# Lone first layers for chunks 4 and 5, full-width lone squares, and another output stage

### What does this kernel compute?

```python
e = stack([tbl_f[ids[:, f]] for f in range(39)], axis=1)          # 512 x 39 x 16
z0 = einsum('bid,bjd->bdij', e, e).reshape(B, 16, 39 * 39)
cur0 = relu(einsum('bdk,kl->bld', z0, W0))                        # 128 maps
next_h, direct0 = split(cur0, 2, axis=1)                          # 64 and 64
z1 = einsum('bid,bjd->bdij', e, next_h).reshape(B, 16, 39 * 64)
cur1 = relu(einsum('bdk,kl->bld', z1, W1))                        # 128 maps
z = sum(concat([direct0, cur1], axis=1), axis=-1)                 # 512 x 192
h = concat([z, dense_ctx], axis=1)                                # 512 x 208
h = maximum(h @ W_top1 + b_top1, 0.0)                             # 512
h = maximum(h @ W_top2 + b_top2, 0.0)                             # 256
y = h @ W_top3                                                    # 512 x 1
```

### What was edited?

Chunks 4 and 5 are now loaded alone and run their first layers alone; pairs begin with chunks 6 and 7. GpSimd issues the block of the squares first in a pair's load. VectorE waits for a chunk's blocks one by one in every chunk. A lone chunk's squares are multiplied on all 128 rows, with weights that are zero in the second half (one more weight tile). The first 492 outputs are now weighted by VectorE and summed over partitions by one matmul with ones. For the last 20 samples the second dense layer is computed with samples on partitions, its bias added by a matmul issued earlier; VectorE applies the maximum, the weights and the sum in one instruction, and a 32 x 32 transpose turns the column into a row. The output goes out in two stores.

```diff
+JOINT = 6
...
-TILES0 = SQUARES + 1
+TILES0 = SQUARES + 2
 TILES1 = POS * HB
 
 
-BEHIND = [(1,), (2,), (3,)] + [(c + 1, c + 2) if c % 2 else () for c in range(PICKED - 1, CH - 2)] + [(CH - 1,), ()]
+BEHIND = ([(c + 1,) for c in range(JOINT - 1)]
+          + [(c + 1, c + 2) if c % 2 else () for c in range(JOINT - 1, CH - 2)] + [(CH - 1,), ()])
 L0_AT = [5, 0, 3, 4] + [3] * (CH - 4)
 AHEAD = 4
+
+LOADS = [(PICKED,), (PICKED + 1,)] + [(c, c + 1) for c in range(JOINT, CH - 1, 2)] + [(CH - 1,)]
+FIRST_SQUARES = (POS - 1, *range(POS - 1))
+LOAD_OF = {c: n for n, load in enumerate(LOADS) for c in load}
...
+        def slot_of(c):
+            return c // 2 % XS
+
+        def loaded_of(c):
+            return 16 * sum(1 for load in LOADS if load[0] <= c and slot_of(load[0]) == slot_of(c))
+
+        def row_at(c):
+            return sum(WIDTHS[n] for n in LOADS[LOAD_OF[c]] if n < c)
...
+            sp.wait_ge(rows_set, 1)
+            sp.dma_start(b2_row_sb[0:1, :], b2_row).then_inc(mlp_in, 16)
+            sp.dma_start(wt3_row_sb[:, :], wt3_row.broadcast_to([LAST, H2])).then_inc(mlp_in, 16)
             for c in range(PICKED, CH):
                 sp.wait_ge(gathered[c % ES], gathered_of(c))
-                rows = x_pair[c // 2][:, pair_at(c):pair_at(c) + WIDTHS[c]]
+                rows = x_rows[LOAD_OF[c]][:, row_at(c):row_at(c) + WIDTHS[c]]
...
-            sp.wait_ge(y_ready, len(COLS))
-            sp.dma_start(out, y_sb[:, :]).then_inc(stored, 16)
-            sp.wait_ge(stored, 16)
+            sp.wait_ge(y_ready, 1)
+            sp.dma_start(out[:, 0:LATE], y_sb[:, :]).then_inc(stored, 16)
+            sp.wait_ge(late_turned, 1)
+            sp.dma_start(out[:, LATE:], y_row[0:1, 0:LAST]).then_inc(stored, 16)
+            sp.wait_ge(stored, 32)
...
-            def load_pair(m):
-                chunks = range(2 * m, min(2 * m + 2, CH))
-                for c in chunks:
+            def load(n):
+                first = LOADS[n][0]
+                for c in LOADS[n]:
                     pool.wait_ge(x_stored[c % ES], stored_of(c))
-                pool.wait_ge(prod_ready, unit1(2 * (m - XS) + 1, U1 - 1) + 1)
-                for a in range(POS):
+                if first // 2 >= XS:
+                    pool.wait_ge(prod_ready, unit1((first // 2 - XS) * 2 + 1, U1 - 1) + 1)
+                at = pair_at(first)
+                for a in FIRST_SQUARES if len(LOADS[n]) > 1 else range(POS):
                     pool.indirect_dma_start(
-                        out=x[:, m % XS, a, 0:sum(WIDTHS[c] for c in chunks)], out_offset=None,
-                        in_=x_pair[m][0:F, :],
+                        out=x[:, slot_of(first), a, at:at + sum(WIDTHS[c] for c in LOADS[n])], out_offset=None,
+                        in_=x_rows[n][0:F, :],
                         in_offset=bass.IndirectOffsetOnAxis(ap=index_sb[:, a:a + 1], axis=0),
-                    ).then_inc(x_in[m % XS][a], 16)
+                    ).then_inc(x_in[slot_of(first)][a], 16)
...
-            for c in range(1, PICKED + 2):
+            for c in range(1, PICKED + 1):
                 gather(c, 0, GATHERS[c])
-            gather(PICKED + 2, 0, AHEAD)
+            gather(PICKED + 1, 0, AHEAD)
             pool.wait_ge(index_in, 16)
-            for m in range(PICKED // 2, (CH + 1) // 2):
-                load_pair(m)
-                for c in (2 * m + 2, 2 * m + 3):
-                    if c < CH:
-                        gather(c, AHEAD if c % 2 == 0 else 0, GATHERS[c])
-                if 2 * m + 4 < CH:
-                    gather(2 * m + 4, 0, AHEAD)
+
+            for n in range(len(LOADS)):
+                load(n)
+                if n + 1 < len(LOADS):
+                    for c in LOADS[n + 1]:
+                        gather(c, AHEAD if c == LOADS[n + 1][0] else 0, GATHERS[c])
+                if n + 2 < len(LOADS):
+                    gather(LOADS[n + 2][0], 0, AHEAD)
...
-                        ins = nc.tensor.matmul(acc0[c % 2][:, 0:WIDTHS[c]], w0_sum[half_of(c), SQUARES, :],
-                                               prod[half_of(c), u % RING, 0, 0:WIDTHS[c]],
+                        rows = half_of(c) if both else slice(0, P)
+                        tile = SQUARES if both else SQUARES + 1
+                        ins = nc.tensor.matmul(acc0[c % 2][:, 0:WIDTHS[c]], w0_sum[rows, tile, :],
+                                               prod[rows, u % RING, 0, 0:WIDTHS[c]],
...
-            def mlp_y(part):
-                lo, hi = COLS[part]
-                for m in range(M2):
-                    pe.wait_ge(h2_ready, part * M2 + m + 1)
-                    ins = nc.tensor.matmul(y_ps[0:1, lo:hi], wt3_sb[:, m:m + 1], h2_sb[:, m, lo:hi],
-                                           start=(m == 0), stop=(m == M2 - 1))
-                ins.then_inc(y_mm, 1)
+            def mlp_y():
+                pe.wait_ge(rows_set, 2)
+                pe.wait_ge(weighted_ready, 1)
+                nc.tensor.matmul(y_ps[0:1, 0:LATE], ones[:, :], weighted[:, 1, :],
+                                 start=True, stop=True).then_inc(y_mm, 1)
...
+                            mlp_h2()
                         if k == Y_AT:
                             pe.wait_ge(cur1_ready, CH - 1)
-                            mlp_y(0)
+                            mlp_y()
+                            pe.wait_ge(rows_set, 4)
+                            pe.wait_ge(h2_ready, M2)
+                            nc.tensor.matmul(late_ps[0:LAST, 0:H2], one_row[:, :], b2_row_sb[:, :],
+                                             start=True, stop=False)
                         if k == H1_DIRECT_AT:
                             pe.wait_ge(h1_ready, M1)
                             mlp_h1(1, 0)
             mlp_h1(1, 1)
-            pe.wait_ge(h2_ready, M2)
-            mlp_h2(1)
-            pe.wait_ge(y_ready, 1)
-            mlp_y(1)
+            for k in range(M1):
+                pe.wait_ge(h1_ready, M1 + k + 1)
+                ins = nc.tensor.matmul(late_ps[0:LAST, 0:H2], h1_sb[:, k, LATE:], wt2_sb[:, k, :],
+                                       start=False, stop=(k == M1 - 1))
+            ins.then_inc(late_mm, 1)
...
+                if part:
+                    return
...
-                elif c % 2 == 0:
-                    dve.wait_ge(x_in[c // 2 % XS][a], loaded_of(c // 2))
+                else:
+                    dve.wait_ge(x_in[slot_of(c)][a], loaded_of(c))
...
-                    rest = x_at(c)[half_of(c), REST, :]
-                    ins = nc.vector.tensor_tensor(prod[half_of(c), u % RING, 0, 0:WIDTHS[c]], rest, rest, ALU.mult)
+                    rows = half_of(c) if len(group) > 1 else slice(0, P)
+                    rest = x_at(c)[rows, REST, :]
+                    ins = nc.vector.tensor_tensor(prod[rows, u % RING, 0, 0:WIDTHS[c]], rest, rest, ALU.mult)
...
+            nc.vector.memset(b2_row_sb[:, :], 0.0).then_inc(rows_set, 1)
+            nc.vector.memset(ones[:, :], 1.0).then_inc(rows_set, 1)
+            nc.vector.memset(one_row[:, :], 0.0).then_inc(rows_set, 1)
+            nc.vector.memset(y_column[:, :], 0.0)
+            dve.wait_ge(rows_set, 3)
+            nc.vector.memset(one_row[0:1, :], 1.0).then_inc(rows_set, 1)
...
+            dve.wait_ge(h2_ready, M2)
+            nc.vector.tensor_scalar(weighted[:, 0, :], h2_sb[:, 0, 0:LATE], wt3_sb[:, 0:1], None,
+                                    ALU.mult).then_inc(first_weighted, 1)
+            dve.wait_ge(first_weighted, 1)
+            nc.vector.scalar_tensor_tensor(weighted[:, 1, :], h2_sb[:, 1, 0:LATE], wt3_sb[:, 1:2],
+                                           weighted[:, 0, :], ALU.mult, ALU.add).then_inc(weighted_ready, 1)
             sum_cur1(CH - 1)
+            dve.wait_ge(late_mm, 1)
+            nc.vector.scalar_tensor_tensor(late_sb[:, :], late_ps[0:LAST, 0:H2], 0.0, wt3_row_sb[:, :],
+                                           ALU.max, ALU.mult, accum_out=y_column[0:LAST, 0:1]
+                                           ).then_inc(late_done, 1)
+            dve.wait_ge(late_done, 1)
+            nc.vector.transpose(y_row[:, :], y_column[:, :]).then_inc(late_turned, 1)
...
+                if p < HALF:
+                    ij[p, SQUARES + 1] = i * F + i
```

More of the change, by code:

```diff
@@ L81, with tower @@
 COLS = [(0, LATE), (LATE, B)]
+LAST = SIZES[-1]
+SQ = 32
 H1_AT, H2_AT, Y_AT, H1_DIRECT_AT = 4, 6, 8, 9
-def tower(nc, ids, table_starts, x_index, x_row, h_row, row_key, dense_t, table, w0a, w0b, w1, wt1, b1, wt2, b2, wt3, out):
+def tower(nc, ids, table_starts, x_index, x_row, h_row, row_key, dense_t, table, w0a, w0b, w1, wt1, b1, wt2, b2, wt3, b2_row, wt3_row, out):
     with ExitStack() as ctx:
@@ L117, in tower @@
         e = sb("e", [P, ES, max(GATHERS) * D])
-        x_pair = [nc.dram_tensor(f"x_pair{m}", [FR, sum(WIDTHS[2 * m:2 * m + 2])], F32, kind="Internal").ap()
-                  if 2 * m >= PICKED else None for m in range((CH + 1) // 2)]
```

(47 more changed lines are left out.)

### Where does the old version spend its time?

The page is one execution under the profiler, slowest core; times in us unless marked ns, Lnnn a source line. Parts: engine busy times, 40 slices in busy tenths (PEclk is TensorE's granted clock), DMA queues, the critical chain, the costliest instruction groups (busy, mean ns, idle before and its releaser), DMA issues.

```text
span 427.2 us, 3177 instructions
## 1 busy us (share of the span) xinstructions
PE 419.7 (98%) x1140; PEld 202.7 (47%) x1140; DVE 289.3 (68%) x280; ACT 39.1 (9%) x73; POOL 260.4 (61%) x204
## 2 busy tenths in 40 slices
PE   8999999998999999999999999999999999999997
PEld 3675646543444444444444444444444444454555
DVE  3237485675887777777787778787777778766500
ACT  1231201100010000000000010000000000000122
POOL 5778888887886888688868887788866006000000
PEclk9999999999999999999999999999999999999999
DMA  4721451066375435650567056623564057003000
GB/s 136 187 66 17 88 97 16 5 122 232 50 135 133 156 37 100 144 191 13 105 110 246 13 97 105 192 72 54 102 160 157 9 95 173 0 2 61 0 1 2
DMA packets 24183, 39.28 MB, mean 92 GB/s; under 512 B 6330, under 2 KB 13158, under 8 KB 24039
## 3 DMA queue, kind: packets, MB, share of 16 engines
q10 hardware_dynamic: 9648, 17.19, 21.8%
q0 software_dynamic: 9776, 17.90, 14.8%
q1 hardware_dynamic: 4742, 3.99, 3.5%
HBM read 21.86 MB, written 1.01 MB: 54 GB/s over the span
## 4 chain that ended last, share of the span: by engine, by line
PE 74%; POOL 17%; issue 5%; DMA 2%; DVE 0%; ACT 0%; DVEq 0%; POOLq 0%
PE acc L355 53%; POOL e L278 16%; PE acc L326 16%; PE acc L377 2%; PE h_ps L367 2%; PE acc L335 2%; DMA x<-x_pair,index_sb 2%; POOL x L289 1%; DMA starts_sb<-table_starts 1%; PE acc L386 0%; POOL rows_sb L297 0%; DVE prod L552 0%; DVE zin_b L585 0%; ACT cur L486 0%; ACT h_sb L497 0%
## 5 line engine op out<-in xcount | busy, mean ns | idle before, releaser
L355 PE MATMUL acc<-prod,w_sb 128*128 128x512 f32 (+3 forms) x680 | 277.8, 568 | 0.5 <-DVE prod L572 0.5
L572 DVE TENSOR_TENSOR prod<-x,h 128x1024 f32<-128x1024 f32 (+3 forms) x170 | 196.7, 1161 | 69.8 <-PE acc L355 51.9
L278 POOL DMA_INDIRECT e<-table,rows_sb x163 | 209.0, 1282 | 49.6 <-issue 47.8
L355 PEld LDWEIGHTS acc<-prod,w_sb 128*128 128x128 f32 x680 | 128.7, 190 | 148.5 <-issue 142.2
L326 PE MATMUL acc<-prod,w_sum 128*128 128x512 f32 (+3 forms) x204 | 85.1, 572 | 1.5 <-ACT x L505 1.3
L540 DVE TENSOR_TENSOR prod<-x 128x1024 f32<-128x1024 f32 (+3 forms) x51 | 57.8, 1160 | 34.9 <-ACT x L505 20.1
L289 POOL DMA_INDIRECT x<-x_pair,index_sb x35 | 50.4, 1441 | 47.2 <-issue 23.9
L326 PEld LDWEIGHTS acc<-prod,w_sum 128*128 128x128 f32 x204 | 38.0, 190 | 46.9 <-issue 42.9
L486 ACT ACTIVATE cur<-acc 128x512 f32<-128x512 f32 (+3 forms) x17 | 9.7, 572 | 204.8 <-PE acc L355 196.6
L465 ACT ACTIVATE h_direct<-acc 128x512 f32<-128x512 f32 (+3 forms) x17 | 9.7, 572 | 135.2 <-PE acc L326 100.6
L585 DVE TENSOR_REDUCE zin_b<-cur 128x32 f32<-128x512 f32 (+3 forms) x17 | 11.0, 647 | 12.5 <-ACT cur L486 12.5
(11 more groups left out here) (27 smaller groups left out, 41.7 us busy)
## 6 DMA issues: line engine op xcount, KB each, us to landing
h<-h_direct ACTq DMA_DIRECT2D x48, 256.0 KB, 6.1
h<-h_direct ACTq DMA_DIRECT2D x12, 240.0 KB, 5.7
e<-table,rows_sb POOLq DMA_INDIRECT x163, 3.2
w_sb<-w SPq DMA_DIRECT2D x1, 1280.0 KB, 9.2
x_pair<-e SPq DMA_DIRECT2D x36, 24.4 KB
h<-h_direct ACTq DMA_DIRECT2D x4, 160.0 KB, 3.7
x<-x_pair,index_sb POOLq DMA_INDIRECT x35, 5.5
wt_sb<-wt SPq DMA_DIRECT2D x1, 512.0 KB, 7.6
```

The costliest lines, as they stand in the source:

```text
L278: pool.indirect_dma_start(out=e[:, c % ES, k * D:(k + 1) * D], out_offset=None, in_=table, in_offset=bass.IndirectOffsetOnAxis(ap=rows_sb[ ...
L355: ins = nc.tensor.matmul(acc1[c % 2][:, 0:WIDTHS[c]], w1_sb[:, t, :], prod[:, u % RING, n, 0:WIDTHS[c]], start=(t == 0), stop=(t == TILES1 ...
L572: nc.vector.tensor_tensor(prod[:, u % RING, :, 0:WIDTHS[c]], x_at(c)[:, a, :].unsqueeze(1).broadcast_to([P, 2, WIDTHS[c]]), h[:, c % 2, 2 ...
```

### What were the times without the change?

| | before |
|---|---|
| measured, median of 3 | 429.09 us |
| profiled execution | 429.08 us, span 427.2 us |
| TensorE busy | 419.7 us (98%), granted clock 0.998 |
| VectorE busy | 289.3 us (68%) |
| GpSimd busy | 260.4 us (61%) |
| ScalarE busy | 39.1 us (9%) |
| indirect gathers on GpSimd | 163, mean 1282 ns |
| indirect loads of x on GpSimd | 35, mean 1441 ns, 5.5 us from issue to landing (median) |

### What happened to the run time?

The kernel now needs 0.53% more time.

The changed kernel took 432.19 us (median of 22 runs, 428.72 to 434.04), the kernel before 429.62 us beside it (22 runs). The ratio is 1.0053, with a 95% interval of 1.0031 to 1.0075: slower by about half a per cent, 2.3 us.

A forecast was written before the change was run, and what follows sets the result against it. TensorE, busy for 98% of the span, was taken as the bound. Gains of 2.9 us against a stall of about 4 us left 1.1 us slower; half of that gave 429.7 us, range 426.8 to 432.0.

The forecast's parts named there:

- within 0.5%: The whole kernel's time within 0.5% of the kernel before, given a chance of 0.54.
- the case that was given a chance of 0.22: The whole kernel slower than the kernel before by over 0.5%, chance 0.22.
- a gain of about 3 us: TensorE's stream over the whole kernel: 2.9 us less, summed without new waits.
- the balance: Whole kernel: new stall at chunks 6 and 7 less the gains, 1.1 us; half was taken as likeliest.
- five issues at 1.7 us: GpSimd ahead of chunks 6 and 7: five more indirect loads, about 1.4 us plus 0.3 each.
- The stall of 1.21 us at chunk 4: Before the joint squares of chunks 4 and 5: the wait for their joint load goes, 1.2 us gained.
- A lone chunk's squares on 128 rows: Chunks 0, 1, 2, 3 and 16: 0.3 us less each on TensorE, together 1.4 us.
- a stall of about 4 us: First product of chunks 6 and 7: TensorE wants it at 148.7, its product ends near 152.9.
- the order of issue: Load of chunks 6 and 7: its issue order leaves room for a shorter stall, so half of 1.1 us was taken.
- Two passes and a bias matmul for four: Output at the end: four passes of the 492-wide output, 1.81 us, get some 0.55 us shorter.
- The last 20 samples' chain: End of the kernel: this chain perhaps 0.3 us shorter.
- The strongest other way: At chunks 6 and 7: shorter loads and an earlier store keep the stall under 1 us; time 426.7 us.

### Why was the prediction right, and where it was wrong?

The forecast was 429.7 us, range 426.8 to 432.0, most likely within 0.5%. By the ratio the changed kernel takes 429.09 x 1.0053 = 431.4 us, inside the range near its top, and 0.53% slower, just past "within 0.5%", in the case that was given a chance of 0.22; the median itself, 432.19, stands beside 429.62 before. The mechanism was right, a gain of about 3 us against a longer wait for the load of chunks 6 and 7; the balance was too small. The recorded terms give a gain of 2.85 and a stall of 4.2, so 1.3 us and not 1.1; and five issues at 1.7 us are 8.5, so that the load would have come at 142.05 and not at 141.6.

**The bound, and the gains.** That TensorE's stream sets the end held: every difference of the span is found in it. The gains came to 2.95 us, forecast 2.85, with single terms off both ways. The stall of 1.21 us at chunk 4 went. A lone chunk's squares on 128 rows gained 0.29 us (5.63 us from the layer's first matmul to the next layer's, instead of 5.92), 0.3 forecast. The Trainium skill, in "TensorEngine Tiling (Array Packing)", section Key Properties, states that a change of the tiling mode drains TensorE. This trace is in line with it, though it shows the cost and not the drain: two passes of 480 columns took 1.00 us up to the next full matmul on 64 rows and 0.80 on 128, and on 64 rows they started 0.09 us later behind the layer's first matmul (4.92 against 4.83). Chunk 6's squares were reached 2.10 us earlier, forecast 1.8.

**Main cause: chunks 6 and 7 are loaded too late.** The forecast moved their load by five indirect loads, to 141.6 us; it was 141.23. It had the first product waiting for the fourth block and ready at 152.9; it was ready at 153.3. There two misses nearly cancelled: the block was issued at 145.59 and not at 146.3, and came 6.49 us later and not 5.4. TensorE idled 4.96 us, forecast about 4. With the loads of chunks 4 and 5 paired again and their layers left alone, the load started at 132.51, the wait was gone, and the kernel took 427.35 us, 0.75% under the kernel before. With the load left as late and the layer that needs it moved four double products on, it took 426.82 us by the median (ratio 0.9968, interval 0.9932 to 1.0004; six of ten runs at 426.04 to 426.86, four about 4 us above). No later pair waited, as forecast: from the squares of chunks 8 and 9 on (200.83 against 195.26) up to those of chunk 14 (338.50 against 332.93) the changed kernel stayed 5.57 us behind.

**The step that failed: the stall was priced at its own length alone.** The forecast took "a stall of about 4 us" and then halved the balance, since the order of issue might shorten it; it shortened nothing, and what the clock does to the passes behind a wait stood at nothing in the sum. But the clock fell during the wait: TensorE's first 5 us behind it ran at a granted clock of 0.50, 1.2 GHz, and the 24 passes of the first layers of chunks 6 and 7 took 13.21 us instead of 10.57, which is 2.64 us. With the wait filled by matmuls of zeros the clock stayed at 1.000 in ten of ten runs, and the same passes took 10.46 us. The Trainium skill, in "TensorE: Matmul & The Clock Gate", section "Part 1: The HAM clock gate", says that the clock goes by how busy TensorE has been lately, with the two states 1.2 and 2.4 GHz. The trace agrees: the granted clock was 1.00 up to 151 us, fell while TensorE idled (0.94 in the microsecond from 151), was 0.50 in each microsecond from 152 to 158, and came back to 1.00 while it worked. In six of 22 runs the mean clock was 1.000, and they took 428.72 to 430.68 us, median 430.4, nearer to the 429.7 of the forecast; none of them was traced.

**A right time for a partly wrong reason.** The load's delay was put down to five more issues alone, 8.0 us. The issues gave 6.48 us of it (GpSimd's last gather ahead of the load ended at 137.40 instead of 130.92), and 1.20 us came from a term that the forecast left as it was, GpSimd's wait for chunk 7's store to DRAM (3.83 us instead of 2.63). That store was issued at 133.07 under the 1 MB spread of chunk 5's maps (130.84), and the load started 8.2 us after it, where it was 4.9 before. That the two misses add up to 7.68 us, beside the 8.0 forecast, was luck. With chunk 5's layer put at the start of chunk 4's second layer, ahead of the store, the load started 4.3 us after the store and TensorE's wait was 3.59 us. The Trainium skill, in "Trainium Kernel Development and Optimization", section Key Constraints, says that the DMAs of SyncE, ScalarE and GpSimd run on the same 16 engines and interleave. In the trace the engines were 84% busy from 134 to 138 us, when both transfers were under way; that share does not show which piece stood behind which.

**The output.** Two passes and a bias matmul for four saved 0.46 us, forecast 0.55. The last 20 samples' chain saved 0.05 us, forecast 0.3: from the sum of the second layer's maps (426.31 against 421.48, +4.83) to the last store's issue (430.47 against 425.69, +4.78) it is as long as before.

**The strongest other way**, GpSimd catching up with a stall under 1 us and 426.7 us, did not come; 426.8 us is what the kernel takes once the wait is out of the way.

### What carries over to other kernels?

Price a new wait of the bounding engine as its length plus what the clock takes behind it: here 4.96 us brought 2.64 us more, while 4.80, 3.59 and 2.53 us in other runs brought 2.17, 1.64 and 1.69, and 1.21 us none. Follow a load back through everything it needs: the queue of its engine, the store that feeds it, and what shares the DMA engines with that store; more issues (6.5 us) and a store under a 1 MB transfer (1.2 us) made 7.7 us. When a layer's input comes late, putting that layer a few products later can be worth more than an earlier load: one number in this kernel's order took its median from 432.19 to 426.82 us, though four of ten runs stayed near 430.

### What did the runs show that was not expected?

- A small store's way to its load doubled by its place: 4.3 to 4.9 us when it was issued ahead of a 1 MB spread or after its end, 8.2 to 9.4 us when issued 0.2 to 2.2 us after its start (133.07 to 141.23; 86.20 to 95.00; 87.04 to 96.39; 134.63 to 143.37; 131.55 to 140.12; 132.91 to 141.61). In two of the short cases, 90.74 and 139.28, the load came 0.30 us behind the issue in front of it, so the store may have been done sooner still. The kernel before had the long way too, at chunks 8 and 9: its store came at 167.86, 0.36 us behind a spread, and the load at 176.69, where TensorE waited for nothing. That the spread is what holds the store is read from these places; no run changed the spread's size alone.
- With chunks 4 and 5 as a pair again, making TensorE faster at the start moved a spread from 1.4 us behind such a store to 0.3 us ahead of it (the spread came 1.33 us earlier, the store 0.36 us later), and turned a wait of 1.21 us at chunk 4 into one of 2.53 us.
- The same kernel runs with and without the clock's fall: 428.72 to 434.04 us for the changed one. Without the idle time the spread of ten runs was 0.8 us.
- A wait of 4.96 us was still 4.80 when TensorE came to it 2.35 us later: the load moved 2.14 us with it, as the spread in its way is set off by TensorE's progress.
